# Selective scan in a hybrid layer: residual added by TensorE and kept by ScalarE, with VectorE's weighted states and ScalarE's table loads in other units

## Chip, cores, metric

The kernel runs on one core of one Trainium2 chip. The metric is the device time of one execution in microseconds (us), lower is better. The time before is the median of 3 runs.

## What is computed

Four stages follow one another on x of shape (4, 1024, 256): attention, a feed-forward block, a selective scan and the same feed-forward block again. Each adds its result to x after a layer norm. The change lies in the scan alone, which is this, cut to what matters:

```python
z = x @ W_z.T
params = x @ W_params.T                      # dt_unproj, B_proj, C_proj
dt = softplus(dt_unproj @ W_dt.T + b_dt)
u = silu(conv(x @ W_x.T))                    # depthwise, 4 taps
A_tilde = exp(dt[..., None] * A)             # 16 states n per channel
B_tilde = (A_tilde - 1.0) / (A + 1e-10)
h = A_t * h + B_t * Bp_t[:, None, :] * u_t[:, :, None]   # along time
y_t = einsum('bn,bdn->bd', C_t, h)
y = (y + u * D_param) * silu(z)
x = x + y @ W_out.T
```

## The kernel before

x is held transposed in SBUF as `xT`, with the channel on the partitions in two halves (f or c = 0, 1). The scan cuts the 4096 tokens into 8 tiles of 512 (t = 0 to 7). Two tiles make one sequence of the batch, so an odd tile takes the state of the even one. A tile has 16 units, one for each state n. Each engine has one queue that is written out by hand, unit by unit, and semaphores tie the queues together. The loop bodies with `if n == ...` decide in which unit an engine does the work for other tiles.

In a unit g = 16 t + n:

- GpSimd multiplies u by B's row into one of six `ring` slots (`make_input`, L1700), three units ahead. It then multiplies the finished states by C's row into `outs` (`weigh`, L1708).
- ScalarE makes the decays exp(dt A) into one of two PSUM pairs `a_bank` (`make_decay`, L1935), two units ahead. It may write a pair only when the scan of unit g - 2 has read it, and, where VectorE weighs unit g - 2, when that weighing is done.
- VectorE scales (L2070) and scans (L2079) each half. For the states in `ON_DVE` its scan goes into `a_bank` and it weighs the unit itself (L2087), in place of GpSimd. In tiles 0 to 6 these are states 3 and 5, in the last tile 3, 6, 9, 12 and 15.
- TensorE adds `outs` over the states in `ys_bank` (`unit_sum`, L1770), three units late.

Around this stands the work for the neighbouring tiles. It uses two PSUM banks, `work0` and `work1`, which are w0 and w1 in the code. TensorE's products for it have the line L1724 (L1748 for the taps). Each silu and the log of ScalarE needs another activation table than exp, so that `silu_u`, `silu_z` and `soft_log` stand between two table loads (L1886 or L1893 or L1911, and L1896 for the way back). The softplus of tile t + 1 ends on VectorE with `soft` in units 11 and 12 (L2030, L2034, L2039). Its last result releases TensorE's `mean(t + 2)` for the norm in unit 13, which in turn releases VectorE's `centre` (L2009), after which ScalarE squares (L1861) in unit 15. `z_half` makes z in units 12 and 14, `silu_z` follows in units 13 and, for the second half, 0 of the next tile.

The output product of a finished tile, `out(t - 1, 0)`, runs on TensorE in unit 15 and `out(t - 1, 1)` in unit 2 of the tile after. VectorE adds each to `xT` (`add`, L2052) in units 15 and 3, and in the last tile in units 5 and 6. The last tile's own two come behind the loop.

Of the kernel before, what the change touches and what calls it, by code (L numbers as in the profile page):

```python
# [13 lines left out]
P = 128  # L14
# [1576 lines left out]
def scan(nc, io, xT, xn, w, begun, bc_scr, next_loads):  # L1591
# [8 lines left out]
    AHEAD = 3  # L1600
    LAG = 3
    D_UNIT = 8
    ON_DVE, ON_DVE_LAST = (3, 5), (3, 6, 9, 12, 15)
    with ExitStack() as ctx:
        m = Mem(nc, ctx)
        wz, wout, wtap, wpar, wdt, b_dt = (w[n] for n in ("wz", "wout", "wtap", "wpar", "wdt", "b_dt"))
        a_col, is_small = w["decay"][:, 1], w["decay"][:, 2]
        d_diag, rec_diag, ones, small_int, par, dt, bc = (begun[n] for n in (
            "d_diag", "rec_diag", "ones", "small_int", "par", "dt", "bc"))
# [110 lines left out]
        def _(pe):  # L1720

            def product(bank, pairs, done):
                for k, (to, x) in enumerate(pairs):
                    mm = nc.tensor.matmul(bank, to, x, start=(k == 0), stop=(k == len(pairs) - 1))  # L1724
                mm.then_inc(done, 1)
# [32 lines left out]

            def out(t, c, bank):
                pe.wait_ge(gated, DC * t + DC)  # L1760
                product(bank[:], [(wout[:, f, c * P:(c + 1) * P], gy[:, f]) for f in range(DC)], out_made)

            def unit_sum(g):
                t, n = g // NS, g % NS
# [16 lines left out]
            for t in range(NT):  # L1781
                more, norm_more = t + 1 < NT, t + 2 <= NT
                for n in range(NS):
                    if t and n == 0:
                        var(t + 1)
                    if t >= TPB and n == 2:

                        pe.wait_ge(z_kept, DC * t)
                        out(t - 2, 1, w1)
                    if more:  # L1790
                        if n == 3:
                            parameters(t + 1)
                        if n == 4:

                            if t >= TPB:
                                pe.wait_ge(x_new, DC * (t - 1))
                            pe.wait_ge(z_kept, DC * t)
                            u_taps(t + 1, 0, (0, 1), w1[:])
                        if n == 5:

                            pe.wait_ge(par_kept, t + 2)
                            step_size(t + 1, 0, w0[:])
                            u_taps(t + 1, 0, (2,), w1[:])
                        if n == 6:
                            u_taps(t + 1, 0, (3,), w1[:])
                        if n == 7:

                            pe.wait_ge(split, SPLIT * (t + 1) + 2)
                            step_size(t + 1, 1, w0[:])
                        if n == 8:  # L1810

                            pe.wait_ge(u_kept, DC * (t + 1) + 1)
                            u_taps(t + 1, 1, (0, 1), w1[:])
                        if n == 9:
                            u_taps(t + 1, 1, (2, 3), w1[:])
                    if n == 12:

                        if more:
                            pe.wait_ge(u_kept, DC * (t + 1) + DC)
                        else:  # L1820
                            pe.wait_ge(x_new, DC * t)
                        z_half(t, 0, w1[:])
                    if n == 14:

                        pe.wait_ge(z_kept, DC * t + 1)
                        z_half(t, 1, w1[:])
                    if norm_more and n == 13:
                        mean(t + 2)
                    if t and more and n == 15:

                        if norm_more:
                            pe.wait_ge(centred, DC * t + DC)
                        else:
                            pe.wait_ge(soft_made, DC * (t + 2))
                        out(t - 1, 0, w0)
                    if not more and n == 5:

                        pe.wait_ge(x_new, DC * (t - 1))
                        pe.wait_ge(normed, DC * (NT + 1 - TPB))
                        out(t - 1, 0, w0)  # L1840
                    if not more and n == 6:
                        out(t - 1, 1, w1)
                    if t * NS + n >= LAG:
                        unit_sum(t * NS + n - LAG)
# [7 lines left out]
        def _(act):  # L1852
# [63 lines left out]
            def soft_one(t, f, bank):  # L1916
# [3 lines left out]
                    act.wait_ge(soft_made, DC * t + f)  # L1920
                nc.scalar.activation(bank, e_part[:, f], ACT.Identity, bias=ones[:]).then_inc(one_made, 1)

            def make_decay(g):
                t, n = g // NS, g % NS
                for f in range(DC):
                    if n == 0:
                        act.wait_ge(soft_made, DC * t + f + 1)
                    if g >= 2:

                        act.wait_ge(scanned, DC * (g - 2) + f + 1)  # L1930
                        if on_dve(g - 2):
                            act.wait_ge(*weighted_by(g - 2))
                            if (g - 2) // NS % TPB == 0:
                                act.wait_ge(state_kept, states_before(g - 2) + 1)
                    nc.scalar.activation(a_bank[g % 2][:, f], dt[:, t % 2, f], ACT.Exp, scale=a_col[:, f, n:n + 1])\  # L1935
                        .then_inc(decays, 1)
# [15 lines left out]
            for t in range(NT):  # L1952
                more, norm_more = t + 1 < NT, t + 2 <= NT
                for n in range(NS):
                    g = t * NS + n
                    if g >= 2 and on_dve(g - 2):
                        keep_state(g - 2)
                    make_decay(g)
                    if g >= 2 and not on_dve(g - 2):
                        keep_state(g - 2)  # L1960
                    if t and n == 0:
                        silu_z(t - 1, 1, w1[:])
                        exp_tables()
                    if t and n == 1:
                        guess(t + 1)
                    if more:
                        if n == 4:
                            keep_par(t + 1)
                        if n == 6:
                            soft_split(t + 1, 0, w0[:])  # L1970
                        if n == 7:
                            silu_u(t + 1, 0, w1[:])
                            exp_tables()
                        if n == 8:
                            soft_split(t + 1, 1, w0[:])
                        if n == 9:
                            soft_exp(t + 1, 0)
                            soft_exp(t + 1, 1)
                        if n == 10:
                            soft_log(t + 1)  # L1980
                            exp_tables()
                        if n == 11:
                            soft_one(t + 1, 0, w0[:])
                            silu_u(t + 1, 1, w1[:])
                            exp_tables()
                        if n == 12:
                            soft_one(t + 1, 1, w0[:])
                    if n == 13:
                        silu_z(t, 0, w1[:])
                        exp_tables()  # L1990
                    if norm_more and n == 15:
                        square(t + 2)
                    if not more and n == 15:
                        silu_z(t, 1, w1[:])
                        exp_tables()
            keep_state(UNITS - 2)
            keep_state(UNITS - 1)

        @block.vector
        def _(dve):  # L2000
# [40 lines left out]
            def gate(t):  # L2041
# [4 lines left out]
                    dve.wait_ge(out_made, DC * t)  # L2046
                for f in range(DC):
                    nc.vector.tensor_tensor(gy[:, f], y_bank[f][:], sz[:, t % 2, f], ALU.mult).then_inc(gated, 1)

            def add(t, c, bank):  # L2050
                dve.wait_ge(out_made, DC * t + c + 1)
                nc.vector.tensor_tensor(x_of(t, c), bank[:], x_of(t, c), ALU.add).then_inc(x_new, 1)  # L2052

            def scale(g, f, with_small):
                t, n = g // NS, g % NS
# [37 lines left out]
            def tiles(with_small):  # L2093
                scale(0, 0, with_small)
                for t in range(NT):
                    more, norm_more = t + 1 < NT, t + 2 <= NT
                    for n in range(NS):
# [9 lines left out]
                            finish(t + 1)  # L2107
                        if t and n == 2:
                            gate(t - 1)
                        if t >= TPB and n == 3:  # L2110
                            add(t - 2, 1, w1)
                        if more and n == 11:
                            soft(t + 1, 0, w0[:])
                        if more and n == 12:
                            soft(t + 1, 1, w0[:])
                        if norm_more and n == 13:
                            centre(t + 2)
                        if t and more and n == 15:
                            add(t - 1, 0, w0)
                        if not more and n == 5:  # L2120
                            add(t - 1, 0, w0)
                        if not more and n == 6:
                            add(t - 1, 1, w1)

            with dve.If(small != 0):
                tiles(True)
# [2 lines left out]
            if on_dve(UNITS - 1):  # L2129
                weigh(UNITS - 1)  # L2130
            gate(NT - 1)
            add(NT - 1, 0, w0)
            add(NT - 1, 1, w1)


def lay_out(v):
# [77 lines left out]
```

## Time and profile before

| | |
|---|---|
| median of 3 runs | 2104.74 us (2104.44 to 2105.03) |
| profiled execution, its own time | 2105.05 us |
| profiled execution, span | 2103.3 us |
| PE busy | 1938.0 us, 92% |
| DVE busy | 1676.9 us, 80% |
| ACT busy | 1062.5 us, 51% |
| POOL busy | 755.2 us, 36% |
| scan | 1264.8 to 1849.6 us of the span |

Engines are PE (TensorE), PEld (its weight loads), DVE (VectorE), ACT (ScalarE) and POOL (GpSimd). Shares of the whole span mix four stages. For this change only the scan's 585 us are of interest. There the times of VectorE's and ScalarE's single instructions, and what each idle gap waited for, say more than the busy shares. Successive instructions of one engine overlap a little in the trace, so the distance from start to start is what one costs in a row of them. A float32 product of 128x128 by 128x512 is four matmul records in the trace for two input halves, 0.43 us apart at TensorE's full clock.

### The profile page before, as it was taken

The numbers are of one execution on the slowest core, as the hardware profiler recorded it, in microseconds if no ns is written. First come the engines' busy times: TensorE is split into PE (matmuls) and PEld (weight loads), VectorE is DVE, ScalarE is ACT, GpSimd is POOL, SyncE is SP. The second block draws the span as 40 slices with busy tenths as digits, with TensorE's granted clock in tenths as the row PEclk, the third lists the DMA queues.
The fourth block names the chain that finished last, engine by engine and source line by source line (L and its number), as shares of the span: only waits on it lengthen the run. The fifth ranks groups of instructions, "written<-read, shape, count | busy, mean of one in ns | idle before, by whom it ended". The sixth has DMA issues, their size and how long they took to land. (4 is left out here: it accounts for less than half of the span.)

```text
span 2103.3 us, 25351 instructions
## 1 busy us (share of the span) xinstructions
PE 1938.0 (92%) x6834; PEld 728.0 (35%) x6834; DVE 1676.9 (80%) x2442; ACT 1062.5 (51%) x1399; POOL 755.2 (36%) x517
## 2 busy tenths in 40 slices
PE   8997999999999999999999997788888988799997
PEld 4441332322232323322444443233333333244443
DVE  5889998998998988964565578999999999945554
ACT  3541666665666666672222236576557557422221
POOL 4662110000000000000100029999999999810000
PEclk9996999999999999999999998999999989999998
DMA  3652112321211121213100013444444445300000
GB/s 103 142 128 52 41 42 45 66 45 42 42 47 42 41 47 41 41 50 118 40 0 0 0 62 92 125 114 118 117 115 116 117 117 152 88 0 20 20 10 31
DMA packets 94539, 138.23 MB, mean 66 GB/s; under 512 B 13600, under 2 KB 52656, under 8 KB 92880
## 3 DMA queue, kind: packets, MB, share of 16 engines
q1 hardware_dynamic: 94416, 136.73, 26.1%
q8 instruction: 61, 1.00, 0.2%
q14 instruction: 62, 0.51, 0.1%
HBM read 110.21 MB, written 26.08 MB: 65 GB/s over the span
## 5 line engine op out<-in xcount | busy, mean ns | idle before, releaser
L915 DVE TENSOR_REDUCE mx<-max_bank 128x1 f32<-128x512 f32 x960 | 617.9, 686 | 64.6 <-PE max_bank L824 64.3
L901 ACT ACTIVATE probs<-score_bank 128x1024 f32<-128x1024 f32 x512 | 496.9, 1021 | 289.2 <-PE score_bank L838 289.0
L824 PE MATMUL max_bank<-ks,qs 96*128 96x512 bf16 x960 | 335.6, 390 | 0.0
L838 PE MATMUL score_bank<-qs,ks 99*128 99x512 bf16 x1024 | 313.2, 389 | 14.9 <-issue 10.2
L1700 POOL TENSOR_TENSOR ring<-u,bc 128x1024 f32<-128x1024 f32 x128 | 302.6, 2374 | 0.0
L1770 PE MATMUL ys_bank<-outs,rec_diag 128*128 128x512 f32 x512 | 253.9, 626 | 45.6 <-POOL outs L1708 23.0
L884 PE MATMUL o_bank<-probs,vg 128*32 128x512 f32 x2048 | 275.4, 610 | 0.7 <-ACT probs L901 0.7
L1708 POOL TENSOR_TENSOR outs<-ring,bc 128x1024 f32<-128x1024 f32 x109 | 258.7, 2373 | 26.3 <-DVE ring L2079 26.3
L784 POOL CAST neg_parts<-neg_max 16x128 bf16<-16x128 f32 x31 | 8.8, 282 | 656.9 <-DVE neg_max L928 656.9
L1935 ACT ACTIVATE a_bank<-dt,decay_s 128x512 f32<-128x512 f32 x256 | 169.4, 684 | 147.4 <-DVE ring L2079 105.6
L1451 ACT ACTIVATE relu_f<-hid_bank_f 128x512 f32<-128x512 f32 x128 | 76.5, 597 | 327.3 <-PE hid_bank_f L1376 282.3
L1501 DVE SCALAR_TENSOR_TENSOR hid_f<-hid_bank_f,relu_f 128x512 f32<-128x512 f32 x128 | 86.8, 687 | 187.1 <-ACT relu_f L1451 186.1
L1352 PE MATMUL y_bank_f<-hid_f,wpr_f 128*128 128x512 f32 x512 | 234.2, 592 | 0.5 <-DVE hid_f L1501 0.5
L2070 DVE SCALAR_TENSOR_TENSOR ring<-a_bank,ring 128x512 f32<-128x512 f32 x256 | 171.4, 670 | 27.1 <-ACT a_bank L1935 26.8
L824 PEld LDWEIGHTS max_bank<-ks,qs 96*128 96x128 bf16 x960 | 94.1, 98 | 281.0 <-DVE mx L915 186.7
L1770 PEld LDWEIGHTS ys_bank<-outs,rec_diag 128*128 128x128 f32 x512 | 100.5, 200 | 186.7 <-issue 132.7
L1022 POOL TENSOR_TENSOR sq_sum_f<-sq_f 128x512 f32<-128x512 f32 x16 | 20.3, 1267 | 391.4 <-ACT sq_f L1049 391.4
L838 PEld LDWEIGHTS score_bank<-qs,ks 99*128 99x128 bf16 x1024 | 99.7, 100 | 122.9 <-issue 27.3
L1352 PEld LDWEIGHTS y_bank_f<-hid_f,wpr_f 128*128 128x128 f32 x512 | 95.9, 190 | 120.7 <-issue 115.8
L2079 DVE TENSOR_TENSOR_SCAN ring<-a_bank,ring 128x512 f32<-128x512 f32 x112 | 135.6, 1210 | 0.0
L2079 DVE TENSOR_TENSOR_SCAN ring<-a_bank,state,ring 128x512 f32<-128x512 f32 x106 | 134.7, 1271 | 0.0
L1376 PE MATMUL hid_bank_f<-xn_f,wfc_f 128*128 (+1 forms) x256 | 119.5, 600 | 3.2 <-POOL eps_col_f L991 3.2
(216 smaller groups left out, 2149.4 us busy)
## 6 DMA issues: line engine op xcount, KB each, us to landing
bc<-bc_scr SPq DMA_DIRECT2D x128, 512.0 KB, 4.9
qk_parts<-parts SPq DMA_DIRECT2D x128, 96.0 KB, 1.9
qs<-qk_parts SPq DMA_DIRECT2D x128, 64.0 KB, 4.1
o_scr<-o_sb SPq DMA_DIRECT2D x32, 256.0 KB, 2.1
ks<-qk_parts SPq DMA_DIRECT2D x16, 384.0 KB, 4.7
xin<-in_x_dram SPq DMA_DIRECT2D x8, 512.0 KB, 3.9
ks<-qk_parts SPq DMA_DIRECT2D x16, 256.0 KB, 3.5
qs<-qk_parts SPq DMA_DIRECT2D x32, 128.0 KB, 4.7
```

The source lines that it names most:

```text
L824: nc.tensor.matmul(max_bank[(r + a) % MB][:], qs[r][0:SROWS, half, j, qt * P:(qt + 1) * P], ks[r][0:SROWS, j, kh * TW:(kh + 1) * TW], star ...
L838: mm = nc.tensor.matmul(score_bank[pair][:, j % 2], ks[r][0:MROWS, j, kt * P:(kt + 1) * P], qs[r][0:MROWS, qh, j, :], start=True, stop=True)
L884: mm = nc.tensor.matmul(o_bank[32 * j:32 * j + 32, :], vg[r][:, kt, j], probs[:, s % 2, j], start=(kt == 0), stop=(kt == QT - 1))
L901: nc.scalar.activation(probs[:, s % 2, 2 * pair:2 * pair + 2], score_bank[pair][:], ACT.Exp, scale=SOFTMAX_SCALE).then_inc(probs_ready, 1)
L915: nc.vector.tensor_reduce(mx[:, a // HU, a % HU:a % HU + 1], max_bank[(r + a) % MB][:], AX_X, ALU.max)\
L1352: mm = nc.tensor.matmul(y_bank[c][:], wpr[:, f, c * P:(c + 1) * P], hid[:, f], start=(f == 0), stop=(f == FC - 1))
L1700: nc.gpsimd.tensor_tensor(ring[:, g % RING], u[t % 2][:], bc[:, g % BC, 0:1].to_broadcast([P, DC, TW]), ALU.mult).then_inc(inputs, 1)
L1708: nc.gpsimd.tensor_tensor(outs[:, g % OUTS], ring[:, g % RING], bc[:, g % BC, 1:2].to_broadcast([P, DC, TW]), ALU.mult).then_inc(weighted, 1)
L1770: mm = nc.tensor.matmul(y_bank[f][:], rec_diag[:, f * NS + n], outs[:, g % OUTS, f], start=(n == 0), stop=(n == NS - 1))
L1935: nc.scalar.activation(a_bank[g % 2][:, f], dt[:, t % 2, f], ACT.Exp, scale=a_col[:, f, n:n + 1])\
L2070: nc.vector.scalar_tensor_tensor(x, a, 1.0, x, ALU.subtract, ALU.mult).then_inc(scaled, 1)
L2079: nc.vector.tensor_tensor_scan(a if on_dve(g) else x, a, x, state[:, f, n:n + 1] if t % TPB else 0.0, ALU.mult, ALU.add)\
```

## The change

`out` gets a third product per output half: the identity matrix times the old x, ahead of the two with W_out. ScalarE copies the bank to `xT` in the new `keep_x`, and `add` on VectorE goes away. The copies stand in ScalarE's queue where the adds stood in VectorE's: unit 3, unit 15 (ahead of the squares), units 5 and 6 of the last tile, and behind the loop. `ON_DVE` becomes 7, 9 and 15. On TensorE the second step size, the taps of the second half and both z halves come one unit later, with `mean(t + 2)` now ahead of `z_half(t, 0)` in unit 13. On ScalarE `silu_u(0)` moves from unit 7 to 8, the second split from 8 to 9, `silu_u(1)` from 11 to 12 and `silu_z(0)` from 13 to 14.

```diff
-    ON_DVE, ON_DVE_LAST = (3, 5), (3, 6, 9, 12, 15)
+    ON_DVE, ON_DVE_LAST = (7, 9, 15), (3, 6, 9, 12, 15)
+        ident = w["ident"]
             def out(t, c, bank):
                 pe.wait_ge(gated, DC * t + DC)
-                product(bank[:], [(wout[:, f, c * P:(c + 1) * P], gy[:, f]) for f in range(DC)], out_made)
+                product(bank[:], [(ident[:], x_of(t, c))] + [(wout[:, f, c * P:(c + 1) * P], gy[:, f]) for f in range(DC)],
+                        out_made)
...
-                        if n == 7:
+                        if n == 8:
                             pe.wait_ge(split, SPLIT * (t + 1) + 2)
                             step_size(t + 1, 1, w0[:])
-                        if n == 8:
+                        if n == 9:
                             pe.wait_ge(u_kept, DC * (t + 1) + 1)
                             u_taps(t + 1, 1, (0, 1), w1[:])
-                        if n == 9:
+                        if n == 10:
                             u_taps(t + 1, 1, (2, 3), w1[:])
-                    if n == 12:
+                    if norm_more and n == 13:
+                        mean(t + 2)
+                    if n == 13:
                         if more:
                             pe.wait_ge(u_kept, DC * (t + 1) + DC)
                         else:
                             pe.wait_ge(x_new, DC * t)
                         z_half(t, 0, w1[:])
-                    if n == 14:
+                    if n == 15:
                         pe.wait_ge(z_kept, DC * t + 1)
                         z_half(t, 1, w1[:])
-                    if norm_more and n == 13:
-                        mean(t + 2)
...
+            def keep_x(t, c, bank):
+                act.wait_ge(out_made, DC * t + c + 1)
+                nc.scalar.activation(x_of(t, c), bank[:], ACT.Copy).then_inc(x_new, 1)
...
+                    if t >= TPB and n == 3:
+                        keep_x(t - 2, 1, w1)
+                    if not more and n in (5, 6):
+                        keep_x(t - 1, n - 5, (w0, w1)[n - 5])
...
-                        if n == 7:
+                        if n == 8:
                             silu_u(t + 1, 0, w1[:])
                             exp_tables()
-                        if n == 8:
+                        if n == 9:
                             soft_split(t + 1, 1, w0[:])
-                        if n == 9:
                             soft_exp(t + 1, 0)
                             soft_exp(t + 1, 1)
...
                         if n == 11:
                             soft_one(t + 1, 0, w0[:])
+                        if n == 12:
                             silu_u(t + 1, 1, w1[:])
                             exp_tables()
-                        if n == 12:
                             soft_one(t + 1, 1, w0[:])
-                    if n == 13:
+                    if n == 14:
                         silu_z(t, 0, w1[:])
                         exp_tables()
+                    if t and more and n == 15:
+                        keep_x(t - 1, 0, w0)
                     if norm_more and n == 15:
                         square(t + 2)
...
+            keep_x(NT - 1, 0, w0)
+            keep_x(NT - 1, 1, w1)
...
-            def add(t, c, bank):
-                dve.wait_ge(out_made, DC * t + c + 1)
-                nc.vector.tensor_tensor(x_of(t, c), bank[:], x_of(t, c), ALU.add).then_inc(x_new, 1)
```

All calls of `add` go with it.

## Rows read from the trace of the kernel before

**Rows 1.** Groups by line, scan: busy us, mean ns, idle before, releasers
```profile
L1708 POOL TENSOR_TENSOR outs<-ring,bc 128x1024 f32<-128x1024 f32 x109 | 258.7, 2373 | 26.3 <-DVE ring L2079 26.3
```

**Rows 2.** Waits in the scan: us in total, times, longest us
```profile
PE work L1724 <- DVE dt L2039: 38.9, 7, 7.6
...
DVE ring L2070 <- ACT a_bank L1935: 26.8, 20, 5.5
```

**Rows 3.** Timeline of tile 4, VectorE: start us, length us, instruction, idle before
```profile
1581.70 1.21 DVE L2087 TENSOR_TENSOR outs<-a_bank,bc 128x1024 f32<-128x1024 f32 x1
1582.83 1.21 DVE L2079 TENSOR_TENSOR_SCAN ring<-a_bank,ring 128x512 f32<-128x512 f32 x1
...
1599.59 0.69 DVE L2070 SCALAR_TENSOR_TENSOR ring<-a_bank,ring 128x512 f32<-128x512 f32 x1 [0.40 <-ACT a_bank L1935]
...
1614.23 0.68 DVE L2070 SCALAR_TENSOR_TENSOR ring<-a_bank,ring 128x512 f32<-128x512 f32 x1
...
1620.78 0.67 DVE L2070 SCALAR_TENSOR_TENSOR ring<-a_bank,ring 128x512 f32<-128x512 f32 x1
...
1624.21 0.66 DVE L2070 SCALAR_TENSOR_TENSOR ring<-a_bank,ring 128x512 f32<-128x512 f32 x1
...
1625.92 0.66 DVE L2052 TENSOR_TENSOR xT<-work,xT 128x512 f32<-128x512 f32 x1
1626.50 0.68 DVE L2070 SCALAR_TENSOR_TENSOR ring<-a_bank,ring 128x512 f32<-128x512 f32 x1
```

**Rows 4.** Timeline of tile 4, ScalarE, same columns
```profile
1594.92 1.28 ACT L1911 ACT_TABLE_LOAD   x1
...
1598.86 1.30 ACT L1935 ACTIVATE a_bank<-dt,decay_s 128x512 f32<-128x512 f32 x2
...
1612.20 0.60 ACT L1893 ACTIVATE sz<-work 128x512 f32<-128x512 f32 x1
1612.82 1.28 ACT L1896 ACT_TABLE_LOAD   x1
1614.11 1.30 ACT L1935 ACTIVATE a_bank<-dt,decay_s 128x512 f32<-128x512 f32 x2
...
1618.57 1.23 ACT L1861 ACTIVATE sq_s<-xc_s 128x512 f32<-128x512 f32 x2
```

**Rows 5.** Timeline of TensorE at the end of tile 4, same columns
```profile
1614.36 3.45 PE L1724 MATMUL work<-xT,mean_w_s 128*128 128x512 f32 x4 [5.79 <-DVE dt L2039]
1617.64 1.88 PE L1770 MATMUL ys_bank<-outs,rec_diag 128*128 128x512 f32 x4
1619.36 1.88 PE L1724 MATMUL work<-xn_s,wz_s 128*128 128x512 f32 x4
...
1622.80 1.88 PE L1724 MATMUL work<-gy,wout_s 128*128 128x512 f32 x4
```

**Rows 6.** The same stretch of TensorE in tile 5, and VectorE beside it
```profile
1687.07 0.68 DVE L2070 SCALAR_TENSOR_TENSOR ring<-a_bank,ring 128x512 f32<-128x512 f32 x1
...
1687.20 3.78 PE L1724 MATMUL work<-xT,mean_w_s 128*128 128x512 f32 x4 [4.80 <-DVE dt L2039]
1690.78 2.71 PE L1770 MATMUL ys_bank<-outs,rec_diag 128*128 128x512 f32 x4
1693.33 1.88 PE L1724 MATMUL work<-xn_s,wz_s 128*128 128x512 f32 x4
...
1697.56 0.66 DVE L2070 SCALAR_TENSOR_TENSOR ring<-a_bank,ring 128x512 f32<-128x512 f32 x1
```

**Rows 7.** TensorE's clock around the mean: busy per engine, PEclk, DMA
```profile
1614.00:1618.00 4.00, 3.64 (x5) 1.69 (x6) 3.90 (x6) 2.44 (x6) 4.00 (x2) 0.58 0.45 91
```

**Rows 8.** Timeline of tile 0: GpSimd from unit 3 on, VectorE's unit 6
```profile
1285.53 4.70 POOL L1700 TENSOR_TENSOR ring<-u,bc 128x1024 f32<-128x1024 f32 x2
...
1288.87 0.67 DVE L2070 SCALAR_TENSOR_TENSOR ring<-a_bank,ring 128x512 f32<-128x512 f32 x1
```

**Rows 9.** Timeline of the scan's end
```profile
1845.19 3.67 PE L1724 MATMUL work<-gy,wout_s 128*128 128x512 f32 x8 [1.47 <-DVE gy L2048]
```

More of the change, by code:

```diff
@@ L2109, in tiles @@
                             gate(t - 1)
-                        if t >= TPB and n == 3:
-                            add(t - 2, 1, w1)
                         if more and n == 11:
@@ L2117, in tiles @@
                             centre(t + 2)
[L2118 to L2123, printed above, removed]
             with dve.If(small != 0):
@@ L2131, in _ @@
             gate(NT - 1)
-            add(NT - 1, 0, w0)
-            add(NT - 1, 1, w1)
 def lay_out(v):
```

## The prediction

> **What bounds the kernel now.** I read the page first, to see which stage the edited lines work in. All lie in the scan, so the other stages are taken as unchanged. Next come the groups by line in the scan and the waits. GpSimd idles 26.3 us, waiting for VectorE's scans [rows 1], so it isn't the bound. VectorE's only wait of weight is for ScalarE's decays, 26.8 us in 20 gaps [rows 2], and none is for GpSimd. The longest gap, 5.5 us, is the scan's first instruction, which leaves 21.3 us in 19 gaps in units 7, 10 and 11 of tiles 0 to 6, some 3 us a tile. There ScalarE's table-load bursts crowd. So the scan is VectorE's own instructions plus these gaps. Last comes the timeline at the end of a tile, where the reader is to see how much slack ScalarE and TensorE have between the last softplus result and the next tile's first scale.
>
> **VectorE's own work.** A weighing costs 1.13 us from start to start (1582.83 - 1581.70), an add 0.58 (1626.50 - 1625.92) [rows 3]. Seven more weighings in tiles 0 to 6 cost 7.9. Of the 16 adds, 14 lie in the loop and give back 8.1. Sum -0.2 us. GpSimd loses seven weighings of 2.37 us [rows 1]. It has slack, so that is worth nothing.
>
> **The bursts in units 8 to 12.** A silu burst takes 1.29 + 0.62 + 1.29 = 3.2 us, the log burst 3.94 (1598.86 - 1594.92) [rows 4]. Spread over 8, 10 and 12, each has nearly a free unit behind it. VectorE's weighing of 7 and 9 delays ScalarE's decays of 9 and 11, but gives it 1.13 us too. Walking the queues with these distances leaves 1.1 us in front of unit 11 in even tiles (the small state copies of even tiles add to ScalarE's line) and 0.1 in odd ones. Over tiles 1 to 6 that is 3.6 us. The old gaps, -21.3 us, go. The bounds are 0 and 2 us a tile.
>
> **The end of a tile, where the change adds a wait.** Call D the start of VectorE's first scale after `soft(t + 1, 1)`, 1614.23 in tile 4 and 1687.07 in tile 5 [rows 3, 6]. TensorE's mean is released then, 0.13 us after D, having waited up to 7.6 us a time [rows 2, 5]. Before, `z_half(t, 0)` had run ahead of this wait, and `z_half(t, 1)` followed. Now both stand behind it in TensorE's in-order queue, and the product of the finished tile behind them, with a third more work. On ScalarE the new copy waits for that product, and the squares and all decays of the next tile are queued behind the copy. VectorE waits for those decays.
>
> The chain from D:
> - release: 0.13 us;
> - the mean and the next four matmuls. In tile 4 they take 3.28 + 1.72 = 5.00 [rows 5], in tile 5 3.58 + 2.55 = 6.13 [rows 6]. I take 5.57, the middle;
> - two unit sums and the second z half, 1.72 each (1619.36 - 1617.64) [rows 5], 5.16;
> - the product with six matmuls at 0.43, 2.58, and 0.2 for the end of the last one and the semaphore.
>
> So the bank is ready at D + 13.65. ScalarE then needs a copy, for which no row stands. The nearest is a silu of such a bank, 0.60 long and 0.62 from start to start; a decay, the other way round, is half of 1.30 [rows 4]. I take 0.62; the other end would add 0.2 us over six tiles. The squares take 1.23, and 0.73 passes from the first decay's start to VectorE's scale (1599.59 - 1598.86) [rows 3, 4]. The first scale of the next tile stands at D + 16.2. Undisturbed it stood at D + 9.98 (1624.21 - 1614.23) and D + 10.49 (1697.56 - 1687.07) [rows 3, 6], the middle 10.24. **The gap is 6.0 us a tile**, in the six tiles 1 to 6 that have the copy: 35.9 us.
>
> Part of it shows earlier. The z half is ready at D + 5.8, its silu and the way back take 1.91 more [rows 4], and the decay of unit 15 comes at D + 8.4, where VectorE wanted it at D + 6.55 (1620.78 - 1614.23) [rows 3]. That is a gap of 1.8 us, inside the 6.0. Tile 0 has this alone: 1.4 to 1.8, taken as 1.5.
>
> TensorE's idle time ahead of the mean grows, as its other work of units 8 to 10 ends long before. The mean's four records lie up to 1.01 us apart instead of 0.43: in 1614 to 1618 us the granted clock was 0.58 [rows 7], a mixture of the levels 1.2 and 2.4 GHz, after 5.79 us of idling [rows 5]. The Trainium skill has the same in "TensorE: Matmul & The Clock Gate", section "What's actually happening": an idle array is throttled by default and activity releases it. By that rule, the trace agrees, the mean stays slow, and z, now behind it, catches a slow part more often than the clock of the tile as a whole suggests.
>
> **Smaller terms.** Weighing unit 15 on VectorE holds the decay of unit 1, with a burst in unit 0: 0.15 us a tile, 0.9. In tile 0 GpSimd has just begun and used to skip unit 3's weighing (two inputs in a row from 1285.53, the first ready at 1287.9, VectorE's unit 6 at 1288.87 [rows 8]). Now it weighs units 0 to 6, every later input comes 2.31 us later, while VectorE loses a weighing and comes 1.13 earlier: waits of 0.2, 1.2, 1.2 and 1.2 us in units 6, 7, 8 and 10, 3.8 in all. The last tile's silu burst in unit 14 meets a held decay: 0.65. Behind the loop nothing covers the products, so each identity costs 0.86 us, two records at 0.43, 1.7 in all (the eight records of now take 3.67 us [rows 9]). The copies against the adds: nothing. The other 14 identities lie in TensorE's idle time, save the one in the chain, which is counted.
>
> **Sum.** -0.2 - 21.3 + 3.6 + 35.9 + 1.5 + 0.9 + 3.8 + 0.65 + 1.7 = +26.5. On the profiled execution's own 2105.05 that is 2131.6, on the median, 0.3 lower, 2131.3. I say 2131.
>
> A page speaks of table loads otherwise: the Trainium skill, "ScalarE: Activation LUTs", section "What ACT_TABLE_LOAD costs", has 1283 ns and a drain of 1380 ns behind it for each switch of sets. The rows have 1.28 us and the next instruction 1.29 after the start (1614.11 - 1612.82) [rows 4].
>
> **Rivals.**
> 1. *The end chain is shorter.* If the idle before the mean did not leave TensorE slow, mean and z would take 3.44 instead of 5.57, 2.1 less in six tiles, 12.8 less: 2118. Against it stand both tiles looked at.
> 2. *The copy is hidden, and the change is faster.* The place is unit 15 of ScalarE, the price the 35.9 us. Without it the sum is 2095. Then the product must be there when ScalarE comes to the copy. It decides at D + 9.2: there the gap is 1.6 us and all six together cancel the rest; at D + 7.6 the gap is gone. For it: in tile 4 the add came at 1625.92 and found the product ready. Against it: the product ended at 1622.80 + 1.88, D + 10.45 [rows 5], late for this even in the old order.
> 3. *Hidden copy, but late z*: the 1.8 us gap stays in six tiles, 2095 + 11 = 2106, no change.
> 4. *More waits.* GpSimd, weighing 0 to 6 in a row, is 1 to 2 us late in the later tiles too, or z runs wholly at the low clock (1.2 us a tile): 7 to 15 us more, 2138 to 2146. For it: GpSimd's margin in front of units 8 to 10 shrinks to about 1 us. Against it: the new gap at each tile's start lets GpSimd catch up.
> 5. *Loads that hold the engine longer.* If both loads of a burst held it one load longer, 1.28 each, unit 11 would come some 2.6 us later in six tiles: 2147. The rows speak against it. It is the drain of the page named above.
>
> **How the numbers follow.** Forecast (2124 to 2138) 0.68; rival 1 0.09; rival 2 0.09; rival 3 0.04; rival 4 0.09; rival 5 0.01. Leaving out rivals 2 and 3, 0.13 together, and the far tails, the range is 2112 to 2142. About 0.2% (4 us) is what a measurement can tell from no change. Slower 0.86, within it 0.04, faster 0.10.
>
> **What would show it.** In the changed profile VectorE's wait for decays in the scan should be about 50 us in place of 26.8, with gaps of some 2 us in front of unit 15's scale and 4 in front of unit 0's in tiles 1 to 6. ScalarE should wait for TensorE at the copy's line, six times 3 us or more. The gaps of units 8, 11 and 12 should be near 1 us a tile. If the copy's wait is under 1 us, the chain step is wrong; if units 8 to 12 still show 3 us, the burst step is; if VectorE waits for GpSimd beyond tile 0, rival 4 holds.

## The result, and the profile after

The changed kernel takes 2129.76 us, the median of 4 runs (2127.14 to 2131.61), against 2104.59 before (2104.30 to 2105.03). The ratio is 1.0115, with a 95% interval of 1.0102 to 1.0127: slower by 1.2%, 25 us. The forecast was 2131, range 2112 to 2142. The profiled execution took 2131.61 us with a span of 2129.8, which is 26.5 us more span than before.

The page of the changed kernel: its head, then two groups of its fifth part (line, engine, tiles; busy us, mean ns; idle before and its releaser).

```profile
span 2129.8 us, 25430 instructions
...
PE 1961.5 (92%) x6866; PEld 738.9 (35%) x6866; DVE 1676.4 (79%) x2433; ACT 1068.8 (50%) x1415; POOL 739.2 (35%) x510
...
L1709 POOL TENSOR_TENSOR outs<-ring,bc 128x1024 f32<-128x1024 f32 x102 | 240.2, 2355 | 64.1 <-DVE ring L2088 63.7
...
L2079 DVE SCALAR_TENSOR_TENSOR ring<-a_bank,ring 128x512 f32<-128x512 f32 x256 | 172.0, 672 | 48.4 <-ACT a_bank L1941 44.5
```

VectorE is as busy as before, to 0.5 us. GpSimd has seven weighings fewer and idles 64.1 us in place of 26.3 [rows 1]. The saved work bought nothing, as VectorE is what GpSimd waits for. What grew is VectorE's idle time ahead of its scale. The waits from the scan on (us in total, times, longest us) say where it comes from.

```profile
DVE ring L2079 <- ACT a_bank L1941: 44.5, 23, 5.4
...
ACT xT L1927 <- PE work L1725: 42.0, 10, 9.1
ACT sz L1895 <- PE work L1725: 41.0, 7, 6.8
PE work L1725 <- DVE dt L2052: 38.4, 7, 6.8
...
ACT e_part L1905 <- PE work L1725: 11.0, 6, 2.7
...
DVE ring L2079 <- POOL ring L1701: 3.6, 4, 1.1
```

The first line answers to 26.8 us [rows 2]. Two lines are new and large: ScalarE waits 42.0 us at the copy (L1927) and 41.0 at silu of z (L1895), both for TensorE (of the 42.0, 26.7 lie in tiles 1 to 6, 4.4 to 4.5 each time; the rest is in the last tile and behind the loop). TensorE itself waits as long as before for the softplus (38.4 against 38.9 us [rows 2]). The chain can be followed in tile 4. First VectorE, with start, length, and idle before.

```profile
1626.98 0.68 DVE L2079 SCALAR_TENSOR_TENSOR ring<-a_bank,ring 128x512 f32<-128x512 f32 x1
...
1634.94 0.69 DVE L2079 SCALAR_TENSOR_TENSOR ring<-a_bank,ring 128x512 f32<-128x512 f32 x1 [1.33 <-ACT a_bank L1941]
...
1642.28 0.69 DVE L2079 SCALAR_TENSOR_TENSOR ring<-a_bank,ring 128x512 f32<-128x512 f32 x1 [3.80 <-ACT a_bank L1941]
```

TensorE in the same stretch:

```profile
1627.12 3.44 PE L1725 MATMUL work<-xT,mean_w_s 128*128 128x512 f32 x4 [4.85 <-DVE dt L2052]
1630.39 1.88 PE L1725 MATMUL work<-xn_s,wz_s 128*128 128x512 f32 x4
1632.11 3.60 PE L1772 MATMUL ys_bank<-outs,rec_diag 128*128 128x512 f32 x8
1635.54 1.88 PE L1725 MATMUL work<-xn_s,wz_s 128*128 128x512 f32 x4
1637.26 1.02 PE L1725 MATMUL work<-xT,ident_s 128*128 128x512 f32 x2
1638.12 1.88 PE L1725 MATMUL work<-gy,wout_s 128*128 128x512 f32 x4
```

And ScalarE:

```profile
1632.31 0.60 ACT L1895 ACTIVATE sz<-work 128x512 f32<-128x512 f32 x1 [5.22 <-PE work L1725]
1632.92 1.28 ACT L1898 ACT_TABLE_LOAD   x1
1634.22 1.30 ACT L1941 ACTIVATE a_bank<-dt,decay_s 128x512 f32<-128x512 f32 x2
...
1640.04 0.60 ACT L1927 ACTIVATE xT<-work 128x512 f32<-128x512 f32 x1 [4.38 <-PE work L1725]
1640.53 1.14 ACT L1863 ACTIVATE sq_s<-xc_s 128x512 f32<-128x512 f32 x2
1641.57 1.29 ACT L1941 ACTIVATE a_bank<-dt,decay_s 128x512 f32<-128x512 f32 x2
```

D is 1626.98. TensorE is released at D + 0.14 and works without a gap until the product with the identity and W_out is done. ScalarE copies at D + 13.06, squares, makes the decay, and VectorE's first scale of tile 5 comes at D + 15.3. Undisturbed it was D + 10 [rows 3]. The decay of unit 15, held by the z half, costs the 1.33 us gap on the way.

Read off VectorE's timeline, the gaps ahead of its scales add up like this (us in all tiles):

| gap ahead of the scale of | before | after |
|---|---|---|
| units 7, 8, 11, 12 | 21.6 | 4.0 |
| unit 15 | 0 | 12.4 |
| unit 0 of tiles 2 to 7 | 0 | 22.4 |
| unit 1 | 0 | 0.6 |
| tile 0, waiting for GpSimd | 0 | 3.6 |
| the scan's first instruction | 5.5 | 5.4 |
| sum | 27.1 | 48.4 |

That is 21.3 of the 26.5 us. The end of the scan, with two identity products on the path, took 2.1 us more, and VectorE's own work 0.6 more. The rest, 2.5 us, arose ahead of the scan, where nothing is changed (see the last section).

### The profile page after: what moved, and what is told of

Read it like the earlier page. It is cut to its first block and busy times, and to the rows that moved or that the text cites. A ratio compares the mean times of both kernels' runs of the same rounds, so it can differ in the third digit from the quotient of the medians.

```text
span 2129.8 us, 25430 instructions
## 1 busy us (share of the span) xinstructions
PE 1961.5 (92%) x6866; PEld 738.9 (35%) x6866; DVE 1676.4 (79%) x2433; ACT 1068.8 (50%) x1415; POOL 739.2 (35%) x510
## 5 line engine op out<-in xcount | busy, mean ns | idle before, releaser
L838 PE MATMUL score_bank<-qs,ks 99*128 99x512 bf16 x1024 | 312.0, 387 | 15.3 <-issue 10.6
L1709 POOL TENSOR_TENSOR outs<-ring,bc 128x1024 f32<-128x1024 f32 x102 | 240.2, 2355 | 64.1 <-DVE ring L2088 63.7
L2079 DVE SCALAR_TENSOR_TENSOR ring<-a_bank,ring 128x512 f32<-128x512 f32 x256 | 172.0, 672 | 48.4 <-ACT a_bank L1941 44.5
L2088 DVE TENSOR_TENSOR_SCAN ring<-a_bank,state,ring 128x512 f32<-128x512 f32 x100 | 127.2, 1272 | 0.0
L2088 DVE TENSOR_TENSOR_SCAN ring<-a_bank,ring 128x512 f32<-128x512 f32 x104 | 126.1, 1213 | 0.0
```

The lines of the kernel that those rows point to most:

```text
L838: mm = nc.tensor.matmul(score_bank[pair][:, j % 2], ks[r][0:MROWS, j, kt * P:(kt + 1) * P], qs[r][0:MROWS, qh, j, :], start=True, stop=True)
L1709: nc.gpsimd.tensor_tensor(outs[:, g % OUTS], ring[:, g % RING], bc[:, g % BC, 1:2].to_broadcast([P, DC, TW]), ALU.mult).then_inc(weighted, 1)
L2079: nc.vector.scalar_tensor_tensor(x, a, 1.0, x, ALU.subtract, ALU.mult).then_inc(scaled, 1)
L2088: nc.vector.tensor_tensor_scan(a if on_dve(g) else x, a, x, state[:, f, n:n + 1] if t % TPB else 0.0, ALU.mult, ALU.add)\
```

## The experiments

Each measured time is a median, and each ratio is against the kernel before, which ran beside them at 2105 to 2106. The gaps come from one profiled execution of each kernel; that of the kernel before is the one of the first part. D and the gaps are as above.

**The order of z and mean on TensorE.**

```diff
-                    if norm_more and n == 13:
-                        mean(t + 2)
                     if n == 13:
...
                         z_half(t, 0, w1[:])
+                    if norm_more and n == 13:
+                        mean(t + 2)
```

> The changed kernel with one thing reordered: TensorE's z_half(t, 0) goes ahead of mean(t + 2) in unit 13, so it no longer stands behind mean's wait for the softplus. My theory (an in-order chain from the softplus through TensorE to ScalarE's copy): VectorE's gap in front of unit 15's scale (1.3 to 2.6 us a tile) is gone, the gap in front of unit 0's scale stays near 3.8 us, as the chain to the copy and the undisturbed time both move by 1.7 us: 10 to 12 us less than the changed kernel, 2118 to 2120 us. Rival (ScalarE's late bursts make the gaps, whatever TensorE's order): both gaps stay, 2130 us.

Measured: 2113.06, ratio 1.0049 (1.0033 to 1.0065). The gaps of unit 15 are gone in all tiles but the last, as the theory has it and the rival doesn't. But the saving, 16.7 us, is larger than expected (the six runs lie between 2111.45 and 2122.13; in the profile the gaps fell by 16.0). The waits, then TensorE in tile 4 (D = 1615.83):

```profile
ACT xT L1927 <- PE work L1725: 55.2, 10, 8.7
...
DVE ring L2079 <- ACT a_bank L1941: 28.6, 16, 5.5
```

```profile
1610.71 1.88 PE L1725 MATMUL work<-xn_s,wz_s 128*128 128x512 f32 x4
1615.97 1.98 PE L1725 MATMUL work<-xT,mean_w_s 128*128 128x512 f32 x4 [3.37 <-DVE dt L2052]
1617.79 3.60 PE L1772 MATMUL ys_bank<-outs,rec_diag 128*128 128x512 f32 x8
```

With z ahead, TensorE idles only 3.4 us before the mean in tiles 2, 4 and 6, and the mean takes 1.98 in place of 3.44 us. I had left the clock out of the expectation. The gap of unit 0 stays: 2.3 us after even tiles, 3.7 after odd ones, where TensorE still idled 5.1 us and the mean was slow. So the chain through the copy is a cause of its own, apart from z's place.

**The clock in the chain.** Eight products of no use, and then four, ahead of the mean:

```diff
                     if norm_more and n == 13:
+                        pe.wait_ge(u_kept, DC * (t + 1) + DC)
+                        for k in range(8):
+                            nc.tensor.matmul(w1[:], wz[:, k % DC, 0:P], xn[:, k % DC, at(t)], start=(k % DC == 0),
+                                             stop=(k % DC == DC - 1))
                         mean(t + 2)
```

> The changed kernel with eight more z products (of no use, overwritten) ahead of mean(t + 2), so that TensorE works until shortly before the softplus result and its clock is up when the mean starts. Theory: the mean and z take 3.4 instead of 5.5 us, the gaps of unit 15 and unit 0 shrink by 1.6 to 2.1 us a tile in sum: 10 to 14 us less than the changed kernel, 2116 to 2120 us. Rival (the low clock of the mean doesn't matter for the time): 2130 us.

Measured: 2127.04, ratio 1.0103 (1.0087 to 1.0120), a miss. TensorE in tile 4, with D = 1621.97:

```profile
1617.10 7.03 PE L1821 MATMUL work<-xn_s,wz_s 128*128 128x512 f32 x16
1623.97 1.88 PE L1725 MATMUL work<-xT,mean_w_s 128*128 128x512 f32 x4
1625.69 1.88 PE L1725 MATMUL work<-xn_s,wz_s 128*128 128x512 f32 x4
```

Mean and z are at the full clock in every tile (3.44 us together), but the useless products ran past the release and the mean began at D + 2.0. The experiment gave back what it won. With four:

> As the run with eight idle z products, but with four, as eight ran 1.9 us past the softplus result and delayed the mean by as much as the faster clock gave back. Theory: the mean starts at D + 0.13 again and it and z take 3.44 in place of 5.0 (even tiles) and 6.3 us (odd tiles): about 2.1 us a tile less, 2115 to 2119 us. Rival (the low clock in the mean costs nothing): 2130 us.

Measured: 2121.12, ratio 1.0076 (1.0059 to 1.0094), 8.6 us less than the changed kernel and 2 above the expected range. The mean and z of tile 5, then the mean of tile 6:

```profile
1698.19 1.98 PE L1725 MATMUL work<-xT,mean_w_s 128*128 128x512 f32 x4 [1.21 <-DVE dt L2056]
1700.01 1.88 PE L1725 MATMUL work<-xn_s,wz_s 128*128 128x512 f32 x4
```

```profile
1771.80 1.98 PE L1725 MATMUL work<-xT,mean_w_s 128*128 128x512 f32 x4 [3.15 <-DVE dt L2056]
```

Mean and z took 3.5 us in four tiles and 5.2 in three, where TensorE idled 3.1 to 3.4 us between the useless products and the release. In tile 6 it idled 3.15 us too and they took 3.5, so the length of the idle time does not decide alone. In the changed kernel they took 5.58 on average over seven tiles. So the low clock does cost time, 8.6 us by the medians and 7.1 by the gaps of the two profiles, and the rival of no cost is out. The gap of unit 0 stayed at 3.7 to 3.8 in tiles 2 to 7, and unit 15's gap took 6.5 of the 7.1.

**The residual's part and the schedule's part.** The adds back on VectorE, all else as changed:

```diff
-                product(bank[:], [(ident[:], x_of(t, c))] + [(wout[:, f, c * P:(c + 1) * P], gy[:, f]) for f in range(DC)],
-                        out_made)
+                product(bank[:], [(wout[:, f, c * P:(c + 1) * P], gy[:, f]) for f in range(DC)], out_made)
...
-                    if t and more and n == 15:
-                        keep_x(t - 1, 0, w0)
...
+                        if t and more and n == 15:
+                            add(t - 1, 0, w0)
```

(and the other copies and adds likewise)

> The changed kernel without the residual's part: no identity product, no copy on ScalarE, the adds on VectorE as before; the weighed states 7, 9, 15 and the moved bursts stay. Theory: the gaps in front of unit 0's scale go (-22.4 us), the adds come back (14 of 0.58, +8.1), the end of the scan is 1.9 us shorter: 2114 us, with the gaps of unit 15 still there (10 to 12 us). Rival (the copy is harmless, the moved bursts cost it all): 2130 us or more.

Measured: 2119.58, ratio 1.0065 (1.0048 to 1.0081). No gap ahead of unit 0 was left, so the identity product and the copy made those. But 5 us of the expected gain were missing, and in their place stood new gaps of 1.3 to 1.8 us ahead of unit 7 in tiles 3 to 6.

The residual alone, on the kernel before:

> The kernel before with the residual's part alone: identity product and copies on ScalarE, old bursts and states 3, 5. Theory: z no longer stands behind the mean, but the product does, ready at D + 11.9 on average; then copy, squares and decay put the next tile's first scale at D + 14.5 against 10.24: 4.2 us a tile for six tiles, 25, less 8.1 for the adds, plus 1.9 at the end: 2120 to 2124 us. The old gaps of units 8, 11 and 12 (21 us) stay. Rival (the copy alone is hidden, and costs only together with the moved bursts): 2098 to 2104 us.

Measured: 2130.20, ratio 1.0116 (1.0099 to 1.0133). Alone it costs as much as the whole change, 6 us more than expected. The copy is not hidden in the old schedule either. Gaps ahead of unit 0 are 3.4 and 4.7, and behind them unit 1 waits another 1.0, which I had not counted. The waits from the scan on:

```profile
DVE ring L2080 <- ACT a_bank L1941: 54.4, 31, 5.5
...
ACT xT L1927 <- PE work L1725: 63.3, 10, 10.2
```

The weighed states alone, again on the kernel before (`ON_DVE = (7, 9, 15)`):

> The kernel before with the weighed states 7, 9 and 15 alone. Theory: seven more weighings, +7.9 us, GpSimd's waits in tile 0, +3.6, the gaps of units 8, 11 and 12 about as large as before: 2115 to 2118 us. Rival (the places of the weighed states remove the gaps themselves): 2096 to 2104 us.

Measured: 2124.43, ratio 1.0088 (1.0070 to 1.0106), a miss by 6 us, and the same missing piece as with the adds back. In tile 4, TensorE and then ScalarE:

```profile
1585.62 5.40 PE L1748 MATMUL work<-xn_s,wtap_s 128*128 128x512 f32 x8 [2.04 <-DVE xT L2052]
```

```profile
1593.83 0.69 ACT L1903 ACTIVATE e_part<-work,b_dt_s 128x512 f32<-128x512 f32 x1 [3.97 <-PE work L1724]
```

TensorE's taps of unit 4 wait for VectorE's add of unit 3 (they share the bank) and then run slowly. ScalarE's split of unit 6, queued ahead of the decays, waits 4 us for them. The taps' waits for the add are no longer than before in sum (5.3 us in both profiles), but the split's grew from 11.3 to 18.4 us, and VectorE's gaps ahead of units 7 and 8 in tiles 1 to 6 from 7.4 to 18.4. My reading is that while VectorE weighed units 3 and 5, it asked for the decays late enough for the split to fit, and that without those two weighings it doesn't.

The moved bursts alone (states 3 and 5, adds on VectorE):

> The kernel before with the moved bursts and TensorE work alone (states 3 and 5, adds on VectorE). Theory: one gap of 1.2 to 1.9 us in front of unit 11's scale (no weighing gives ScalarE time), gaps of 2 us in front of unit 15's, gaps of unit 7 or 8 about 1 us: 28 to 32 us of waits against 21.5: 2110 to 2115 us. Rival (spreading the bursts pays by itself): 2092 to 2100 us.

Measured: 2107.95, ratio 1.0017 (1.0007 to 1.0027). The waits from the scan on:

```profile
ACT sz L1894 <- PE work L1725: 42.8, 7, 6.7
...
DVE ring L2070 <- ACT a_bank L1936: 23.4, 16, 2.4
```

Gaps of 1.7 (even) and 0.9 (odd) ahead of unit 11 and 1.3 to 2.4 ahead of unit 15 replace the old ones in nearly the same sum. There was less ahead of unit 7 than I expected (0.2 us in all), hence 2 us under the range. The run with the adds back differs from this one in the weighed states alone and has 6.1 us ahead of unit 7 in tiles 3 to 6. That bears out the reading of the run before.

**The add of unit 3.** With the adds back, but the second half of each tile's residual left with TensorE and ScalarE:

```diff
-                product(bank[:], [(wout[:, f, c * P:(c + 1) * P], gy[:, f]) for f in range(DC)], out_made)
+                product(bank[:], [(ident[:], x_of(t, c))] * c + [(wout[:, f, c * P:(c + 1) * P], gy[:, f]) for f in range(DC)],
+                        out_made)
...
-                        if t >= TPB and n == 3:
-                            add(t - 2, 1, w1)
+                    if t >= TPB and n == 3:
+                        keep_x(t - 2, 1, w1)
```

> As the run with all adds back on VectorE, but the second half of each tile's residual (unit 3) stays with TensorE and ScalarE. Theory for the 5 us that the run with all adds back took more than expected: VectorE's add of unit 3 comes late, TensorE's taps of unit 4 wait for it, and the split of unit 6 and the decays wait for them. So ScalarE's wait at the split falls from 21.2 to about 11 us, VectorE's gaps in front of unit 7 (1.3 to 1.8 us a tile) go, and six adds of 0.58 with them: 2109 to 2113 us. Rival (the gap of unit 7 comes from the moved bursts): the gaps stay and 2116 us.

Measured: 2107.72, ratio 1.0008 (0.9998 to 1.0018), 12 us less than with all adds back and 1 under the expected range. ScalarE's wait at the split and VectorE's, first with all adds back, then with the half:

```profile
DVE ring L2070 <- ACT a_bank L1936: 27.6, 16, 5.5
ACT e_part L1904 <- PE work L1725: 21.2, 6, 4.2
```

```profile
DVE ring L2080 <- ACT a_bank L1941: 21.2, 12, 5.6
...
ACT e_part L1905 <- PE work L1725: 10.2, 6, 2.5
```

The gaps ahead of unit 7 are gone in all tiles but tile 0, where GpSimd makes it. So of the two halves of the residual, the copy in unit 3 pays, and the copy in unit 15 costs.

**The product and its copy where nothing waits for the softplus.** From the kernel with z ahead of the mean:

```diff
                         if n == 10:
+                            if t:
+                                pe.wait_ge(split, SPLIT * (t + 1) + 4)
+                                out(t - 1, 0, w0)
                             u_taps(t + 1, 1, (2, 3), w1[:])
...
-                    if t and more and n == 15:
...
-                        out(t - 1, 0, w0)
...
                         if n == 11:
+                            if t:
+                                keep_x(t - 1, 0, w0)
+                                act.wait_ge(x_new, DC * (t - 1) + 1)
                             soft_one(t + 1, 0, w0[:])
...
-                    if t and more and n == 15:
-                        keep_x(t - 1, 0, w0)
```

> z_half(t, 0) ahead of the mean, and the finished tile's first product moved from unit 15 to TensorE's unit 10, its copy to ScalarE's unit 11 ahead of soft_one, where the bank is free and nothing waits for the softplus. Theory: the gaps of units 15 and 0 are both gone, 18 us less than the kernel with z ahead of the mean (2113): 2094 to 2098 us, below both kernels. Rival (the copy on ScalarE costs a gap wherever it stands): a gap of 2 to 4 us in front of unit 12's scale and 2105 to 2115 us.

Measured: 2090.59, ratio 0.9934 (0.9917 to 0.9951), 3 us under the expected range. It beats both kernels, by 15 and 39 us. Against the kernel with z ahead of the mean the gaps fell by 18.1 us, as expected, and 4.3 us of the two profiles' difference arose ahead of the scan. The waits from the scan on, then TensorE and ScalarE around the product and the copy of tile 4:

```profile
ACT xT L1923 <- PE work L1725: 13.9, 3, 8.7
...
DVE ring L2076 <- ACT a_bank L1937: 10.5, 8, 5.4
```

```profile
1585.93 1.02 PE L1725 MATMUL work<-xT,ident_s 128*128 128x512 f32 x2
1586.79 1.88 PE L1725 MATMUL work<-gy,wout_s 128*128 128x512 f32 x4
```

```profile
1587.58 1.30 ACT L1937 ACTIVATE a_bank<-dt,decay_s 128x512 f32<-128x512 f32 x2
1588.82 0.57 ACT L1923 ACTIVATE xT<-work 128x512 f32<-128x512 f32 x1
```

The product is done at 1588.67 and ScalarE comes to the copy 0.15 us later, without a wait. VectorE's waits for decays fall from 44.5 to 10.5 us, of which 5.4 is the scan's start. The rival, a gap ahead of unit 12, is not there in any tile.

The same with z again behind the mean:

> The kernel with the early product and copy (2090.6), but z_half(t, 0) again behind the mean, as in the changed kernel. Theory: only the gap in front of unit 15's scale comes back, none in front of unit 0's. The early product shortens TensorE's idle time ahead of the mean to 2 or 3 us, so that the mean and z take 3.5 to 5.2 us and the gap is 0 to 1.7 us a tile: 2092 to 2099 us. Rival (z's place behind the mean also holds the next tile's first scale): 2105 us or more.

Measured: 2103.15, ratio 0.9985 (0.9976 to 0.9994). Only the gaps of unit 15 came back, 1.4 to 2.1 us in six tiles, 10.2 in all, and none ahead of unit 0. The kind of gap was as expected, the time 4 us above the range: TensorE idled 4.0 to 4.2 us before the mean in tiles 2 to 6, not 2 to 3, and mean and z took 5.2 to 6.1 us. The gaps of the two profiles differ by 9.4 us, the medians by 12.6; 3.5 us of the profiles' difference arose ahead of the scan.

Two choices of the weighed states on top of the early product:

```diff
-    ON_DVE, ON_DVE_LAST = (7, 9, 15), (3, 6, 9, 12, 15)
+    ON_DVE, ON_DVE_LAST = (3, 5), (3, 6, 9, 12, 15)
```

> The kernel with the early product and copy, with states 3 and 5 weighed by VectorE in place of 7, 9 and 15. Theory: seven weighings fewer on VectorE, -7.9 us, GpSimd's waits in tile 0 gone, -3.5, the gap of unit 11 grows from 0.5 to 1.3 us on average, +5.5: 2083 to 2087 us. Rival (GpSimd, with 69.3 us of work a tile against VectorE's 69, becomes the bound): VectorE waits for its inputs and 2090 us or more.

Measured: 2086.79, ratio 0.9915 (0.9901 to 0.9929), the lowest median here, though its interval overlaps that of the version with states 7, 9 and 15. From the scan on VectorE waits for decays only, and GpSimd hardly waits:

```profile
DVE ring L2076 <- ACT a_bank L1937: 16.1, 10, 5.4
POOL outs L1709 <- DVE ring L2085: 4.5, 3, 2.0
```

GpSimd is no bound yet, but has little slack left. VectorE weighs seven units fewer (7.9 us of work), and its gaps grew by 1.8 us in the profile. So the third weighing on VectorE buys nothing here; number and places of the weighed states were changed together, and which of the two counts was not tested.

```diff
-            return g % NS in (ON_DVE if g // NS < NT - 1 else ON_DVE_LAST)
+            return g % NS in ((3, 9, 15) if g < NS else ON_DVE if g // NS < NT - 1 else ON_DVE_LAST)
```

> The kernel with the early product and copy, with states 3, 9 and 15 weighed by VectorE in tile 0 alone (7, 9 and 15 later). Theory: GpSimd, which has just begun, skips unit 3's weighing, and its inputs come 2.3 us earlier up to unit 10: VectorE's waits for them fall from 3.5 to about 1.2 us: 2088 us. Rival (the wait only moves to a later unit): 2090.6 us.

Measured: 2089.66, ratio 0.9926 (0.9913 to 0.9939). VectorE's waits for GpSimd in tile 0 fell from 3.5 to 2.5 us and moved to units 9, 10 and 12. Between theory and rival, nearer to the rival. By the times alone the two versions can't be told apart.

## Why the prediction was right, point by point

- **What bounds the scan.** VectorE's own work plus its waits for decays. Right: the difference in the scan is its gaps (21.3 of 22.0 us there).
- **VectorE's own work** was to change by -0.2 us and changed by +0.6, too small to look into.
- **The bursts.** Predicted 1.1 us ahead of unit 11 in even tiles and 0.1 in odd ones, 3.6 in all. The gaps are 0.99 and 0.07, with some of 0.1 to 0.3 ahead of unit 7, 4.0 in all. Right, but with a cover I had not named. The walk took the split of unit 6 as given. With states 7, 9 and 15 that holds only because the second half's add left VectorE: with the adds back 1.3 to 1.8 us stand ahead of unit 7. The log stands between two loads because the kernel loads the set `natural_log` for it; no run tries it with the set that the kernel loads for exp.
- **The chain at the tile's end.** Mean and what follows it were put at 5.57 us and took 5.58 on average over seven tiles. The product's end was put at D + 13.65. In tile 4 the copy starts at D + 13.06, in tile 5 at D + 14.36, on average over six tiles at D + 13.73. One mis-sized term is the last one: from the copy to VectorE's scale I counted 0.62 + 1.23 + 0.73 = 2.58, and it took 2.24 (1642.28 - 1640.04). I had taken the length of two merged squares for their distance, though the next instruction starts before the second one ends, and the copy too hides 0.1 us. The other is the undisturbed way of VectorE, put at 10.24: in the changed kernel it was 10.50 on average, taking both gaps out. The two gaps together came to 5.5 us a tile instead of 6.0, so the chain, with tile 0, cost 34.2 and not 37.4 us.
- **TensorE's idle time ahead of the mean** was to grow. It did not: 38.4 us in seven waits, 38.9 before. This step was wrong, but no term of the sum hung on it, and the mean stayed slow all the same.
- **That the copy is the cause** stood on reading two queues. The runs show it for the copy together with its identity product: adds back, no gap ahead of unit 0; residual alone on the old schedule, the same gaps; product and copy in units 10 and 11, none. That z behind the mean is a cause beside it is shown by the pair with the early product, 2090.59 against 2103.15 (9.4 us of it in the gaps).
- **The clock.** Its cost is shown by the four useless products: 8.6 us less than the changed kernel. Rival 1 is out, as the mean stayed slow in every tile of the changed kernel. As the rule of the Trainium skill in "TensorE: Matmul & The Clock Gate" ("What's actually happening") has it, what TensorE did before decided: from its start to the next instruction's the mean took 1.72 us where TensorE had worked through (the run with eight useless products), and 3.3 to 3.6 in the changed kernel, after 4.7 us of idling or more.
- **GpSimd in tile 0.** 3.8 predicted, 3.6 measured, and none in later tiles. The z product behind the mean took 1.7 to 3.0 us, in sum 2.8 above the full clock's 1.72 in seven tiles and not 1.2 in each. So both halves of rival 4 are out. **Unit 15's weighing** was to cost 0.9 ahead of unit 1 and cost 0.6. **The end of the scan.** 1.7 predicted, 2.1 measured. **Last tile's burst.** 0.65 predicted, 0.60 measured.
- **Rivals 2 and 3**, the hidden copy, are out: ScalarE waits 4.4 to 4.5 us at the copy in each of the six tiles. Rival 5 is out too: in the changed kernel's scan the next instruction starts 1.29 or 1.30 us after the load's start (1634.22 - 1632.92) behind 50 of the 74 table loads. Behind the other 24 it comes later, nearly always after a wait for TensorE or VectorE. With the residual alone, where few such waits stand there, it is 1.29 or 1.30 us behind 72 of the 74.
- VectorE's waits for decays were to be about 50 us in all and are 44.5. The sum, +26.5, and the profiled execution's +26.5 agree to the tenth by chance. 2.5 of the measured ones don't belong to the change, and the chain was 3.2 too dear.

What stays open is how the costs of the parts add up: residual alone +25, weighed states alone +19, bursts alone +2, and all three together +25. Taken in one order, against the kernel before: weighed states +19, moved bursts added +15, the copy of unit 3 added +2, the copy of unit 15 added +25. So behind the moved bursts the two copies are worth -12 and +23. In another order the steps differ (residual alone +25), and that was not taken apart.

## What to carry to other kernels

Moving an operation to an idle engine is not free where that engine's queue feeds the bound: look at what is queued behind the wait that moves along with it, and when the producer is done, not at how busy the engine is. Before putting a consumer into an in-order queue, find the slot where its producer is done already. Here a product whose inputs were ready in unit 3 and whose bank was free in unit 10 stood in unit 15, behind a wait for something else. Moving it took 22 us off with z ahead of the mean and 27 with z behind it. Both reorderings together turned a loss of 25 us into a gain of 15. And when work is spread over other slots, check the slots it leaves as well, for they may have been the cover of a third engine's lateness.

## What the runs showed of the hardware

The stages ahead of the scan are the same in all kernels here, yet the scan's first scale comes at 1264.62 us in one profile and at 1270.63 in another, and the changed kernel's four runs lie 4.5 us apart. One place is in the first stage's projection. The same product of the changed kernel and of the one with the early product:

```profile
152.74 3.78 PE L337 MATMUL lat_bank<-xn,wdkv 128*128 128x512 f32 x4 [2.76 <-POOL xn L273]
```

```profile
151.18 1.98 PE L337 MATMUL lat_bank<-xn,wdkv 128*128 128x512 f32 x4 [2.75 <-POOL xn L273]
```

The windows view around it (us, busy and count of PE, PEld, DVE, ACT, POOL, then PEclk, DMA share, GB/s), again of the two:

```profile
150.00:156.00 6.00, 3.26 (x4) 1.51 (x5) 5.26 (x9) 1.68 (x3) 5.80 (x6) 0.68 0.00 0
```

```profile
150.00:156.00 6.00, 4.82 (x11) 2.20 (x12) 4.72 (x8) 2.87 (x5) 6.00 (x6) 1.00 0.10 23
```

The granted clock was 0.68 in the one stretch and 1.00 in the other, and the same product behind the same idle time took 3.78 or 1.98 us. So a difference of 2 to 4 us between two medians here may lie in TensorE's clock at places the edit doesn't touch. The gaps of the scan tell more than the totals.

ScalarE's copy of a 128x512 bank to SBUF took 589 ns on average, about that of silu (597 ns), and the next instruction, where it had nothing to wait for, started 0.49 us after the copy's start.
